# Head halves interleaved in the stored key and query weights, two strided transfers for the keys' exchange, and a new order of every engine's list

**Trace summary.** How to read it: one execution, slowest core, us unless ns; L and a number is a source line. 1 busy time by engine, 2 the same in 40 slices (tenths; PEclk the granted TensorE clock), 3 DMA queues, 4 the chain that set the end, 5 groups by cost and what they waited for, 6 DMA issues and landing times.

```text
span 468.2 us, 14490 instructions
## 1 busy us (share of the span) xinstructions
PE 406.7 (87%) x4978; PEld 330.5 (71%) x4979; DVE 354.1 (76%) x826; ACT 261.3 (56%) x636; POOL 270.0 (58%) x327
## 2 busy tenths in 40 slices
PE   6699999798999997898999866228899999999993
PEld 2466887586777676677777655127899999999992
DVE  3778999788899897898998964332877777777771
ACT  4588898587788787788878762001322222222220
POOL 2577878677787785786887784333233333333211
PEclk8999999989999999999999988655999999999997
DMA  7435333834443643643534321125676666565420
GB/s 255 143 90 147 94 116 114 129 109 103 107 144 95 168 93 76 168 91 105 142 93 130 75 80 41 49 91 172 237 253 224 229 243 230 217 240 199 194 86 0
DMA packets 35852, 65.21 MB, mean 139 GB/s; under 512 B 6031, under 2 KB 21717, under 8 KB 35808
## 3 DMA queue, kind: packets, MB, share of 16 engines
q1 hardware_dynamic: 32128, 58.19, 39.8%
q0 software_dynamic: 3488, 6.36, 4.8%
q10 hardware_dynamic: 192, 0.08, 0.1%
HBM read 31.73 MB, written 7.33 MB: 83 GB/s over the span
## 4 chain that ended last, share of the span: by engine, by line
PE 50%; DVE 17%; DMA 14%; issue 6%; SPq 5%; ACT 4%; POOL 1%; another core or an unknown queue 1%; DVEq 0%; POOLq 0%; ACTq 0%
PE ps_u L1412 13%; PE ps_u L1172 10%; DMA awl<-awh 8%; PE ps_s L1172 7%; PE ps_t L1172 6%; SPq L385 4%; DVE small L834 3%; PE ps_s L1208 3%; DVE kT L864 3%; PE ps_t L1218 2%; DVE pTl L799 2%; ACT probs L493 2%; DMA ids_dram<-tokid,placei 2%; DVE aTl L799 1%; PE ps_u L1281 1%
## 5 line engine op out<-in xcount | busy, mean ns | idle before, releaser
L493 ACT ACTIVATE probs<-ps_s,small 128x256 f32<-128x256 f32 x128 | 59.7, 474 | 31.5 <-DVE small L834 31.4
L614 ACT ACTIVATE vh<-k_cos 128x512 f16<-128x512 f32 x23 | 14.5, 629 | 88.3 <-DVE k_cos L1105 88.3
L834 DVE TENSOR_REDUCE small<-ps_s 128x2 f32<-128x512 f32 x64 | 43.9, 686 | 12.3 <-PE ps_s L1208 9.2
L1412 PE MATMUL ps_u<-w2h,vh 128*128 x184 | 50.4, 274 | 0.0
L1412 PE MATMUL ps_u<-w2l,vh 128*128 x184 | 50.2, 273 | 0.0
L1412 PE MATMUL ps_u<-w2h,vl 128*128 x184 | 50.1, 273 | 0.0
L799 DVE SCALAR_TENSOR_TENSOR pTl<-ps_t,pTh 128x512 f16<-128x512 f32 x64 | 43.4, 678 | 0.0
L1172 PE MATMUL ps_u<-lnTh,awh 128*128 128x128 f16 x192 | 33.4, 219 | 7.4 <-DVE vl L799 6.0
L1218 PE MATMUL ps_t<-ident,probs 128*128 128x128 f32 x256 | 39.2, 276 | 0.0
L705 POOL TENSOR_TENSOR w2l<-stage,w2h 128x1024 f16<-128x1024 f32 (+1 forms) x16 | 37.3, 2333 | 2.9 <-POOL stage L696 1.5
L485 ACT ACTIVATE pTh<-ps_t 128x512 f16<-128x512 f32 x64 | 38.1, 600 | 0.4 <-PE ps_o L1172 0.3
(11 more groups left out here) (192 smaller groups left out, 1489.9 us busy)
## 6 DMA issues: line engine op xcount, KB each, us to landing
stage<-in_L_ffn_w_dram SPq DMA_DIRECT2D x32, 512.0 KB, 3.7
kT<-w1h SPq DMA_DIRECT2D x12, 512.0 KB, 3.0
kT<-w1l SPq DMA_DIRECT2D x12, 512.0 KB, 3.8
awh<-w1h SPq DMA_DIRECT2D x11, 512.0 KB, 3.0
awl<-w1l SPq DMA_DIRECT2D x11, 512.0 KB, 3.7
rec_dram<-rec SPq DMA_DIRECT2D x16, 258.0 KB
awl<-awh SPq DMA_DIRECT2D x64, 64.0 KB
xc<-in_ctx_dram SPq DMA_DIRECT2D x16, 128.0 KB, 2.9
```

Source lines behind the costliest of these rows:

```text
L493: ins = act.activation(probs[j % 2][:, i, :], ps_s[:, i, 0:2 * P], ACT.Exp, bias=nmax[j % 2][:, i:i + 1], accum_out=rsum[st.par(AT)][:, h: ...
L614: act.activation(hid[0][par][:, 4 * hf:4 * hf + 4, :], hid32[hf], ACT.Relu).then_inc(hid_high, 1)
L834: dve.tensor_reduce(nmax[j % 2][:, :], ps_s[:, :, 0:2 * P], AX_X, ALU.max, negate=True).then_inc(nmax_ready, 1)
L1412: ins = pe.matmul(ps_u[par][:, 0:D], hid[a][par][:, f, :], (w2h, w2l)[b][:, e, f * D:(f + 1) * D], start=False, stop=((f, a, b) == split[-1]))
```

**Starting point.**

- time, median of 3: 465.28 us (461.86 to 467.28)
- profiled execution: 470.0 us, span 468.2 us
- granted TensorE clock, mean: 0.947
- TensorE busy: 406.7 us, 87%
- VectorE busy: 354.1 us, 76%
- ScalarE busy: 261.3 us, 56%
- GpSimd busy: 270.0 us, 58%
- chain that ended last: PE 50%, DVE 17%, DMA 14%, issue 6%, SPq 5%, ACT 4%

**Computes.**

```
xn = layer_norm(ctx, gamma_x, beta_x); ln = layer_norm(layernorm(x), gamma_l, beta_l)
q = (ln @ Wq) * 64 ** -0.5
k_x, v_x = split(xn @ Wkv);  k_l, v_l = split(ln @ Wkv)
k_x = k_x * cos + concat(-k_x[..., 32:], k_x[..., :32]) * sin      # per head of 64
attn = softmax(q @ concat(k_x, k_l).T) @ concat(v_x, v_l)
x = x + attn @ Wo
f = layernorm(x); eid = argmax(f @ centroids.T)
alpha = sigmoid(sum(f * centroids[eid]))
xln = layernorm(f) * ln_g[eid] + ln_b[eid]
out = x + f + alpha * (relu(xln @ w1[eid] + b1[eid]) @ w2[eid] + b2[eid])
```

**Patch.** The columns of the query weights and of the key half of the key and value weights are stored with the two halves of each head interleaved (feature i of the first half beside feature i of the second), and the rows of the cosine and sine tables likewise. The partner of a partition is then its neighbour, and the exchange is two transfers with a partition stride of 2 instead of four of 32 adjacent partitions. The conversion of these weights at the start is done in more and strided pieces, and the tables come in by eight transfers instead of two. The lists of all five engines are in a new order, and the projections use the PSUM banks in a new one.

```diff
-        N_FIRST, N_CONST = 16 * 2, 16 * 6
+        N_FIRST, N_CONST = 16 * 2, 16 * 12
         UNITS = [
-            ("vx", 0, PJ, ((vx_split, 1, 1),)),
-            ("pref", 2, RT + 1, ((place_seq, PL_N, 1),)),
-            ("vl", 1, PJ, ((vl_split, 1, 1),)),
+            ("aff", 2, RT + 1, ((route_seq, RO_N, 2),)),
+            ("vx", 1, PJ + 1, ((vx_split, 1, 1),)),
+            ("lnT", 2, L + 1, ((lnT_split, 1, 1),)),
+            ("y", 0, WR + 1, ((x1_ready, 1, 1),)),
+            ("q", 1, PJ + 1, ((q_split, 1, 1),)),
+            ("kl", 2, PJ, ((kl_split, 1, 1),)),
+            ("kx", 1, PJ, ((kx_cos, 1, 1),)),
+            ("pref", 0, RT + 1, ((place_seq, PL_N, 1),)),
+            ("vl", 2, PJ, ((vl_split, 1, 1),)),
+            ("fT", 1, RT, ((fT_copied, 1, 1),)),
             ("aT", 0, WR, ((aT_split, 1, 1),)),
-            ("lnT", 2, L, ((lnT_split, 1, 1),)),
-            ("q", 1, PJ, ((q_split, 1, 1),)),
-            ("y", 0, WR, ((x1_ready, 1, 1),)),
-            ("fT", 2, RT, ((fT_copied, 1, 1),)),
-            ("kx", 0, PJ - 1, ((kx_cos, 1, 1),)),
-            ("aff", 2, RT, ((route_seq, RO_N, 2),)),
-            ("kl", 1, PJ - 1, ((kl_split, 1, 1),)),
         ]
+        def paired(a, s, stored):
+            if stored:
+                return a.rearrange("p (g i s) -> p s g i", s=2, i=DH // 2)[:, s]
+            return a.rearrange("p (g s i) -> p s g i", s=2, i=DH // 2)[:, s]
...
-            sp.dma_start(cos_t[:, :], rope_cos).then_inc(consts_in, 16)
-            sp.dma_start(sin_t[:, :], rope_sin).then_inc(consts_in, 16)
+            for t, src in ((cos_t, rope_cos), (sin_t, rope_sin)):
+                for h in range(2):
+                    for s in range(2):
+                        lo = h * DH
+                        sp.dma_start(t[lo + s:lo + DH:2, :], src[lo + s * DH // 2:lo + (s + 1) * DH // 2, :])\
+                            .then_inc(consts_in, 16)
...
-                    for lo in range(0, P, DH):
-                        for a, b in ((lo, lo + DH // 2), (lo + DH // 2, lo)):
-                            sp.dma_start(k_swap[a:a + DH // 2], k_raw[b:b + DH // 2]).then_inc(kx_swapped, 16)
+                    for a, b in ((0, 1), (1, 0)):
+                        sp.dma_start(k_swap[a:P:2], k_raw[b:P:2]).then_inc(kx_swapped, 16)
...  SyncE's step
-                after = st.ahead()
+                load_inputs(st)
+                load_x1(st)
+                swap_keys(st)
                 load_weights(st, 0)
-                load_x1(st)
+                store_record(st)
                 load_weights(st, 1)
-                store_record(st)
-                swap_keys(after)
-                load_inputs(after)
...  ScalarE, conversion of wkv (i < 2) and wq (i == 2); VectorE's aw_low likewise
+                    for s in range(2):
+                        ins = act.activation(paired(whole, s, True), paired(src[:, 0:n], s, False), ACT.Copy, scale=W_SCALE)
...
```

More of the change, by code:

```diff
@@ L475, in aw_high_half @@
                 act.wait_ge(aw_in[i], 16)
-                if i >= 2:
+                if i == 3:
                     src = src.rearrange("p (k n) -> p k n", k=dst.shape[1])
+                else:
+                    n = INNER if i < 2 else KD * INNER
+                    whole = dst[:, 0:n] if i < 2 else aw[0][:, o_q:o_kv]
+                    for s in range(2):
+                        ins = act.activation(paired(whole, s, True), paired(src[:, 0:n], s, False), ACT.Copy, scale=W_SCALE)
+                    if i == 2:
+                        ins.then_inc(aw_high, 1)
+                        return
+                    dst, src = dst[:, INNER:KV], src[:, INNER:KV]
                 act.activation(dst, src, ACT.Copy, scale=W_SCALE).then_inc(aw_high, 1)
@@ L506, in k_copy @@
                     if st.has(PJ + 1):
-                        act.wait_ge(kx_swapped, st.n(PJ + 1, 64))
+                        act.wait_ge(kx_swapped, st.n(PJ + 1, 32))
                     high(kx_ready, st.n(PJ), k_raw, bank("kx")[:, :].rearrange("p (b t) -> p b t", b=NB), 1.0, kx_copied)
@@ L572, in step @@
             def step(st):
-                after = st.ahead()
+                before, after = st.behind(), st.ahead()
+                exp_pair(st, 0)
+                k_copy(st)
+                w_group(before, 1)
+                exp_pair(st, 1)
                 v_high(st, 1)
+                f_copy(st)
+                probs_high(st, 0)
                 attn_high(st)
-                probs_high(st, 0)
+                alpha_tanh(st)
+                exp_pair(st, 2)
+                v_high(st, 0)
                 norm_affine(st)
+                probs_high(st, 1)
                 norm_high(st)
@@ L581, in step @@
                     aw_high_half(3)
-                probs_high(st, 1)
+                exp_pair(st, 3)
                 q_high_half(st)
-                exp_pair(st, 3)
-                f_copy(st)
+                probs_high(st, 2)
                 w_group(st, 0)
[L587 to L590, removed]
+                probs_high(st, 3)
                 k_latent_high(after)
[L592 to L596, removed]
             pipeline(act, step)
@@ L738, in step @@
                 before, after = st.behind(), st.ahead()
-                f2(st)
+                w_low(before, 0)
+                w_scale(before, 1)
+                norm_inputs(st)
+                next_tokens(after)
+                w_low(before, 1)
+                scatter_ids(st)
                 rope(st)
                 k_context_high(st)
[L742 to L745, removed]
+                norm_scales(after)
                 w_scale(st, 0)
-                norm_scales(after)
-                w_low(st, 0)
-                norm_inputs(after)
+                f2(after)
             pipeline(pool, step)
@@ L807, in aw_low @@
                 src = aw_stage[i]
-                if i >= 2:
+                if i == 3:
                     src = src.rearrange("p (k n) -> p k n", k=hi.shape[1])
+                else:
+                    dve.wait_ge(aw_high, i + 1)
+                    n = INNER if i < 2 else KD * INNER
+                    all_h, all_l = (hi[:, 0:n], lo[:, 0:n]) if i < 2 else (a[:, o_q:o_kv] for a in aw)
+                    for s in range(2):
+                        ins = dve.scalar_tensor_tensor(paired(all_l, s, True), paired(src[:, 0:n], s, False), W_SCALE,
+                                                       paired(all_h, s, True), ALU.mult, ALU.subtract)
+                    if i == 2:
+                        ins.then_inc(aw_split, 1)
+                        return
+                    hi, lo, src = hi[:, INNER:KV], lo[:, INNER:KV], src[:, INNER:KV]
                 low(aw_high, i + 1, lo, src, W_SCALE, hi, aw_split)
@@ L856, in k_sine @@
                 if st.has(PJ):
-                    dve.wait_ge(kx_swapped, st.n(PJ, 64))
+                    dve.wait_ge(kx_swapped, st.n(PJ, 32))
                     dve.tensor_tensor(k_swap, k_swap, sin_t[:, :].unsqueeze(1).broadcast_to([P, NB, P]), ALU.mult)\
@@ L979, in step @@
             def step(st):
-                after = st.ahead()
+                before, after = st.behind(), st.ahead()
+                k_latent_low(st)
+                probs_low(before, 3)
+                row_max(st, 1)
+                place_rank(before)
+                k_cosine(st)
+                if st.first(PJ):
+                    aw_low(2)
+                    aw_low(3)
+                place_row(before)
+                attn_norm(st)
                 v_low(st, 1)
+                row_max(st, 2)
+                route_max(st)
                 attn_low(st)
+                route_index(st)
+                alpha(st)
+                input_stats(st)
+                probs_low(st, 0)
+                v_low(st, 0)
                 row_max(st, 3)
-                probs_low(st, 0)
-                k_context_low(st)
+                k_sine(st)
+                probs_low(st, 1)
+                residual(st)
                 if st.first(L):
@@ L988, in step @@
                 norm_low(st)
-                residual(st)
-                probs_low(st, 1)
+                x1_stats_of(st)
+                input_moments(st)
+                x1_moments(st)
                 q_low(st)
[L992 to L995, removed]
+                k_context_low(st)
+                row_sums(after)
+                route_count(st)
                 row_max(after, 0)
-                route_index(st)
-                input_moments(st)
-                alpha(st)
                 probs_low(st, 2)
[L1001 to L1015, removed]
             pipeline(dve, step)
@@ L1321, in step @@
             def step(st):
-                before, after = st.behind(), st.ahead()
+                before = st.behind()
+                affinities(before)
+                project_v(before, "vx", 0, vx_ready)
+                turn_probs(before, 1)
+                turn_inputs(before)
+                if before.first(L):
```

(19 more changed lines are left out.)

**After the run.** Run time went down by 4.4%.

The changed kernel takes 444.64 us, the median of 4 runs (444.09 to 445.71), against 466.23 us for 4 runs of the kernel before (461.86 to 467.28). The ratio is 0.956, with a 95% interval of 0.949 to 0.962: 4.4% faster. The profiled execution took 445.7 us; that of the kernel before took 470.0 us, above all four of its timed runs, so a few of the microseconds between the two profiles belong to that one execution.

The account below looks back on a forecast made before the run. TensorE and VectorE were taken to bound the stage together, the second stage (178 us) staying untouched. 465.3 us less 10 for the exchange's waits plus 4 of costs gave 459 us, range 449 to 469.

Parts of the forecast that it names:

- That TensorE and VectorE bound the stage together: Where the change acts, both engines bound the kernel: TensorE busy 46.54 and VectorE 45.51 us of 50, 100 to 150 us.
- The ceiling: TensorE's idle time in the 16 steps, 1.1 to 1.9 us each, 18 to 30 us: all any order can win.
- The work itself is not changed: In the 16 steps only idle time can be won; TensorE's work stays 15.3 us a step.
- The exchange as the thing that keeps the idle time alive: VectorE's wait before the sine product, 7.3 us in 180; removing most wins 0.6 us a step, about 10 us.
- The exchange's lateness: Four transfers issued singly, one 2.71 us in the queue, 1.99 us to land; SyncE first waits to store the record.
- The costs set against it: About 3 us of new waits from the new lists, and 1 us of more pieces in the start.
- The way to the other side: A unit behind a later producer loses 0.5 us a step on both engines, about 473 us; slower by over 1%: 0.17.

**Why the prediction was wrong.**

The direction was right and the size was not: 459 us (449 to 469) was forecast from 465.3, a gain of 6 us, and 444.64 us was measured, a gain of 21.6.

**The main cause.** The new order of the engines' lists, with its use of the PSUM banks, is the gain, and not the interleaved weights or the two transfers. With the new lists and the old storage and four transfers the kernel takes 442.8 us, 3.7% less than before on the same chip; with the old lists and the new storage and two transfers it takes 458.2 us beside 459.3 (0.998, 0.993 to 1.003). The order of the lists and the use of the banks were not tried apart. The largest part of it that could be isolated is that three of VectorE's instructions no longer stand still behind GpSimd's passes over the weights. In the old lists, from 60 to 240 us, the keys' low part took 1199 ns on average, the one-hot compare of 8 columns 987 and the running count 297; after the change they take 681, 180 and 162. That is 1.46 us a step in this stretch, and VectorE's busy time fell by 19.2 us in all. With the three freed in the old lists (two read one input from PSUM, and GpSimd's pass over the weights waits for the third) the kernel took 452.9 us beside 464.2, 2.6% less (1.9% to 3.4%), rather more than half of the 4.4%. In the new lists, three reductions with unused results that put 26.1 us back on VectorE made it 459.7 us, 0.9% less than the kernel before on that chip. So the gain hangs on VectorE's time; as 26.1 us is a third more than the 19.2, that run doesn't give the share of the held instructions.

**That TensorE and VectorE bound the stage together** was right. Before, they were busy 46.54 and 45.51 us of the 50 from 100 to 150 us; after, TensorE is busy 50.00 of 50, and it alone sets the step there.

**The ceiling**, TensorE's idle time of 1.1 to 1.9 us a step, 18 to 30 us in all, was right too: the gain is 21.6 us, inside it, and a steady step went from 16.9 to 15.0 us. The forecast named the ceiling and then took 6 us of it.

**"The work itself is not changed"** is the step that failed first. For TensorE it about held: 15.3 us of work a step were forecast, and a step without gaps takes 15.0. For VectorE it took busy time for work. Some 19 us of the 354.1 were standing still, which no row of waits shows: a group of mean 987 ns for 128x8 elements, beside one of 153 ns for another 128x8 instruction of the same engine, was in the trace to be read. Freeing VectorE stood at nothing in the sum; in the old lists it was worth 2.6%, by the ratio about 12 us of 466.2.

**The exchange as the thing that keeps the idle time alive** was wrong in kind. About 10 us were put on VectorE's wait for it, by its 7.3 us in 180. Left out altogether in the old lists, the exchange gave 1.2% (0.4% to 2.0%), about 5 us of 459, and two transfers instead of four gave nothing (0.998, 0.993 to 1.003), though the wait itself fell to 3.2 us: in both, ScalarE still waited over 21 us in 180 for VectorE's row maxima. The exchange's lateness, too, had more behind it than the store of the record that was named: ahead of it SyncE waited 72.7 us in 180 for GpSimd's low part of w2 and 24.9 for the record.

**The costs set against it**, 3 us of new waits and 1 us at the start, came to less than nothing in the steps: from the first batch's residual to the last one's the kernel before took 244.9 us and the one after 216.6. The start took 2.5 us more, and the granted clock was 0.62 from 10 to 20 us there against 0.91 before. Neither half of the change did that alone: the first residual came at 49.8 us with the new lists and the old storage (granted clock 0.94 from 10 to 20 us) and at 50.1 with the new storage and the old lists (1.00), against 50.3 before and 52.8 after; with the whole change and the added reductions it came at 54.5 (0.66). These are single profiled executions, and why the two together start later stays open.

**The way to the other side**, a list in which a unit stands behind a late producer, did not come about in the change, but it is real. In the old lists with the three instructions freed, putting the exchange ahead of the second weight's load in SyncE's list alone made 471.9 us, 2.2% slower than the kernel before, where without this move it was 2.6% faster: ScalarE then waited 19.9 us in 180 for that weight and VectorE 20.6 us for ScalarE.

**What stays open** is the rest, 1 to 2% of the time. With none of the three held and no exchange in the old lists the kernel takes 448.2 us, 2.9% less than before, and TensorE still has gaps of 2.2 us in 100. In the new lists there are none. No single list was shown to own that, nor the banks. ScalarE's wait for VectorE's row maxima, 22.0 us in 180 before, is 11.3 in that run and gone after; what is left of it is the likeliest trace of the rest, argued and not tested.

**What to carry to other kernels.**

Look for instructions whose mean is far from that of others of their shape on the same engine: here the small VectorE instruction that took a microsecond (987 ns) was standing behind GpSimd, and the profile called it busy. Where VectorE is near 90% busy, look for such instructions among those that take all their inputs from SBUF (two tensors, or a tensor and one scalar per partition), and move them away from GpSimd's long passes, or let them read one input from PSUM. A wait in one engine's list says where a loss shows, not what it is worth: leave the waited-for thing out in a run before a sum is built on it.

**What the runs showed of the hardware that was not expected.**

A VectorE instruction can be held for the rest of a GpSimd instruction however small it is: 128x8 elements took up to 1365 ns in the kernel before. Where the inputs lie decides. Reading one input from PSUM instead of SBUF brought the compare from 987 to 217 ns at the same place in VectorE's list, and the count from 720 to 226. In the run in which the compare alone read PSUM, both stand under one pass of GpSimd:

```profile
103.85 0.22 DVE L942 TENSOR_SCALAR oneh<-ps_u,small 128x8 f16<-128x8 f32 x1
104.10 0.78 DVE L944 TENSOR_TENSOR ohcum<-ohcum,oneh 128x8 f16<-128x8 f16 x1
```

```profile
102.74 2.12 POOL L705 TENSOR_TENSOR w1l<-stage,w1h 128x1024 f16<-128x1024 f32 x1
```

The compare goes through in the middle of the pass; the count ends at 104.88, right behind the pass (104.86). Once the count read PSUM too, it took 0.23 us from 103.21 on, under such a pass from 101.86 to 103.98. The instructions with one input in PSUM, such as the low part of the probabilities, stayed at 678 and 681 ns in both kernels beside the same GpSimd passes. GpSimd can be held too. In the kernel after, GpSimd's 128x3 instruction takes 522 ns instead of 195, since it now runs under VectorE's low part of the keys (144.98 to 145.66 us). The row of GpSimd's timeline of the kernel after:

```profile
145.20 0.52 POOL L675 TENSOR_SCALAR small<-small 128x3 f32<-128x3 f32 x1
```

It ends at 145.72, right behind VectorE. The Trainium skill, page "SBUF — State Buffer", section "Who interferes with whom", has this as a rule: the two engines share one pair of ports, whichever instruction comes first keeps it to its end and the other blocks, and a VectorE instruction with at most one SBUF input, outside the two-port modes, does not contend. The trace agrees with that: the compare took 987 ns with its inputs in SBUF and 217 with one in PSUM.

The time did not depend on the exchange's form: four transfers of 32 adjacent partitions took 2.4 us to issue in most steps (up to 5.3 in the kernel before) and two with a partition stride of 2 took 1.1 us in most, and in the old lists the second form left the time where it was (458.2 us beside 459.3).
